# A gated graph layer: folding the message weights into x ahead of the sum over the adjacency matrix

### Which function is being tuned?

```python
def layer(states, adj, W_msg, b_msg, W_ih, W_hh, b_ih, b_hh):   # states = x: 8192 x 128, adj: 8192 x 8192
    agg = adj @ states
    msg = relu(agg @ W_msg.T + b_msg)
    gi = msg @ W_ih.T + b_ih          # split into i_r, i_z, i_n
    gh = states @ W_hh.T + b_hh       # split into h_r, h_z, h_n
    r, z = sigmoid(i_r + h_r), sigmoid(i_z + h_z)
    n = tanh(i_n + r * h_n)
    return (1 - z) * n + z * states
out = layernorm(x + layer(x, ...))    # over the 128 columns, no scale or shift
```

### What was edited?

x is multiplied by the message weights once, before tile 0: TensorE transposes the 64 blocks of x (`turn_x`), ScalarE copies them to `turned`, TensorE multiplies each by the transposed message weights in fp32 (`fold_x`), and the product is split into `x_high`, `x_low` and `x_whole` in place of x. The sum over adj is then the message before bias and ReLU, so the product per tile and its copy go. The second chunk waits for x to have been transposed. The other weights are loaded after that chunk, turned in the middle of tile 0, and the warm-up products go. The last tile's result goes out in two stores instead of four. The diff, cut:

```diff
@@ -150,15 +143,15 @@
-        staged = turned[:, RING - 1, :, :].rearrange("p b (k d) -> p (b k) d", d=D)
-        w_rows = staged[:, 0:7, :]
-        bias_rows = staged[0:7, 7, :]
+        w_rows = work.rearrange("p a (k d) -> p (a k) d", d=D)
+        bias_rows = w_rows[0:7, 7, :]
         w_msg_t = sb("w_msg_t", [P, D])
...
         end_rows = (ps_m, ps_z)
 
-        W_IR, W_IZ, W_IN, W_HR, W_HZ, W_HN = range(6)
+        W_IR, W_IZ, W_IN, W_HR, W_HZ, W_HN, W_MSG = range(7)
...
-                sp.wait_ge(x_low_done_pool, QUARTERS)
+            def await_turned():
+                sp.wait_ge(x_turned, PIECES)
 
             def load_chunk(t, q):
                 slot = q % RAW
@@ -272,25 +264,21 @@
...
+            sp.dma_start(w_rows[:, W_MSG, :], w_msg).then_inc(w_msg_in, 16)
+            for q in range(QUARTERS):
+                load_x(q)
             load_half(0)
             load_half(1)
-            await_split()
+            await_turned()
             load_chunk(0, 1)
             load_rows(0)
+            sp.dma_start(w_rows[:, 0:3, :], w_ih.rearrange("(k e) d -> e k d", e=P)).then_inc(w_in, 16)
+            sp.dma_start(bias_rows[1:4, :], b_ih.rearrange("(k e) -> k e", e=P)).then_inc(w_in, 16)
             for q in range(RAW, CHUNKS):
                 next_chunk(0, q)
             for q in range(CHUNKS):
@@ -305,28 +293,23 @@
                     if q == 0:
                         load_rows(t)
             store(TILES - 2)
-            store_quads()
-            sp.wait_ge(stored, 16 * (TILES - 1 + QUADS))
+            store_pair()
+            sp.wait_ge(stored, 16 * (TILES - 1 + 2))
...
-            def split_x(q):
-
-                ve.wait_ge(x_in[q], 16 * QUADS)
...
+            def split_low(s):
+
+                ps = fold_banks[s % FOLD_BANKS]
+                q, k = divmod(s, PER)
+                ve.wait_ge(x_high_done, s + 1)
+                nc.vector.tensor_tensor(x_low[:, s, :], ps[:, 0:SPLIT * D], x_high[:, s, :].bitcast(fp32), ALU.subtract)
+                if k == PER - 1:
+                    nc.vector.tensor_tensor(x_low_last[:, q, :], ps[:, SPLIT * D:], x_high_last[:, q, :].bitcast(fp32),
+                                            ALU.subtract).then_inc(x_done, 1)
+                else:
+                    nc.vector.tensor_copy(x_whole[:, q, k, :], ps[:, SPLIT * D:]).then_inc(x_done, 1)
...
-                if first and s == RING - 1:
-                    ve.wait_ge(warmed, 1)
+                if first and s < RING:
+                    ve.wait_ge(x_folded, PER * (s + 1))
...
-                if s == 6:
+                if s == 5:
                     ve.wait_ge(msg_high_done, u + 1)
                     nc.vector.tensor_tensor(msg_low[:, :], ps_m[:, :], msg_high[:, :].bitcast(fp32),
                                             ALU.subtract).then_inc(msg_done, 1)
...
-                for c in range(HALVES):
-                    ve.wait_ge(msg_mm, TILES + c)
-                    nc.vector.tensor_scalar(agg[:, part(c)], end_msg[c][:, part(c)], bias[:, B_MSG:B_MSG + 1], 0.0,
+                ve.wait_ge(piece_used, PIECES * TILES)
+                for c in range(HALVES):
+                    nc.vector.tensor_scalar(agg[:, part(c)], sums[1][:, part(c)], bias[:, B_MSG:B_MSG + 1], 0.0,
                                             ALU.add, ALU.max).then_inc(relu_done, 1)
...
             nc.vector.memset(zero[:, :], 0.0).then_inc(consts_done, 1)
             nc.vector.memset(four_eps[:, :], 4 * EPS).then_inc(consts_done, 1)
             nc.vector.memset(minus_half[:, :], -0.5).then_inc(consts_done, 1)
-            for q in range(QUARTERS):
-                split_x(q)
-            prepare_weights()
+            for s in range(2 * PER):
+                split_low(s)
             for s in range(PIECES):
                 turn(0, s, True)
                 lows(0, s, True)
+                if s == 1:
+                    for k in range(8, 11):
+                        split_low(k)
+                if s == 2:
+                    for k in range(11, 15):
+                        split_low(k)
+                if s == 3:
+                    split_low(15)
+                if s == 10:
+                    prepare_weights()
                 early(0, s)
...
+            def copy_turned(q):
+
+                for k in range(PER):
+                    s = q * PER + k
+                    act.wait_ge(x_turned, s + 1)
+                    nc.scalar.activation(turned[:, q, k, :], turned_banks[s % 2][:, :], ACT.Copy).then_inc(xt_done, 1)
+
+            def split_high(q):
+
+                for k in range(PER):
+                    s = q * PER + k
+                    ps = fold_banks[s % FOLD_BANKS]
+                    act.wait_ge(x_folded, s + 1)
+                    if k == PER - 1:
+                        nc.scalar.activation(x_high_last[:, q, :], ps[:, SPLIT * D:], ACT.Copy)
+                    nc.scalar.activation(x_high[:, s, :], ps[:, 0:SPLIT * D], ACT.Copy).then_inc(x_high_done, 1)
+
+            def prepare_weights():
+                act.wait_ge(w_turned, 1)
+                nc.scalar.activation(w_high[:, 0:3, :].rearrange("p k d -> p (k d)"), ps_h[:, 0:3 * D],
+                                     ACT.Copy).then_inc(w_high_done, 1)
+                nc.scalar.activation(w_high[:, 3:6, :].rearrange("p k d -> p (k d)"), ps_m[:, 0:3 * D],
+                                     ACT.Copy).then_inc(w_high_done, 1)
+                nc.scalar.activation(bias[:, :], ps_m[:, 3 * D:3 * D + 7], ACT.Copy).then_inc(w_done, 1)
+                nc.scalar.activation(half_each[:, :], ps_m[:, 3 * D:3 * D + 7], ACT.Copy,
+                                     scale=0.5).then_inc(w_done, 1)
...
             def gru(u, s, odd):
                 if s == 2:
-                    copy_agg(u, odd)
+                    act.wait_ge(piece_used, PIECES * (u + 1))
+                    if not isinstance(u, int) or u:
+                        act.wait_ge(normed, QUADS * u)
+                    nc.scalar.activation(ps_m[:, :], sums[odd][:, :], ACT.Relu,
+                                         bias=bias[:, B_MSG:B_MSG + 1]).then_inc(relu_done, 1)
-                if s == 4:
-                    act.wait_ge(msg_mm, u + 1)
-                    nc.scalar.activation(ps_m[:, :], ps_m[:, :], ACT.Relu,
-                                         bias=bias[:, B_MSG:B_MSG + 1]).then_inc(relu_done, 1)
+                if s == 3:
                     act.wait_ge(relu_done, u + 1)
                     nc.scalar.activation(msg_high[:, :], ps_m[:, :], ACT.Copy).then_inc(msg_high_done, 1)
...
             def last_gru():
-                act.wait_ge(piece_used, PIECES * TILES)
-                act.wait_ge(msg_mm, LAST)
-                for c in range(HALVES):
-                    nc.scalar.activation(agg[:, part(c)], sums[1][:, part(c)], ACT.Copy).then_inc(agg_done, 1)
                 for c in range(HALVES):
                     act.wait_ge(relu_done, TILES + c)
                     nc.scalar.activation(end_high[:, part(c)], agg[:, part(c)], ACT.Copy).then_inc(msg_high_done, 1)
...
-
-            def copy_agg(u, odd):
-                act.wait_ge(piece_used, PIECES * (u + 1))
-                if not isinstance(u, int) or u:
-                    act.wait_ge(msg_mm, u)
-                nc.scalar.activation(agg, sums[odd][:, :], ACT.Copy).then_inc(agg_done, 1)
+                act.wait_ge(normed, QUADS * LAST + len(ACT_QUADS))
+                act.dma_start(out_v[LAST, :, ACT_QUADS[0]:ACT_QUADS[-1] + 1],
+                              y[:, ACT_QUADS[0]:ACT_QUADS[-1] + 1, :]).then_inc(stored, 16)
 
             load_x(0)
             load_x(1)
+            act.wait_ge(w_msg_turned, 1)
+            nc.scalar.activation(w_msg_t[:, :], sums[1][:, 0:D], ACT.Copy).then_inc(w_msg_done, 1)
+            act.wait_ge(x_in[0], 16 * QUADS)
+            load_x(2)
+            copy_turned(0)
+            act.wait_ge(x_in[1], 16 * QUADS)
+            load_x(3)
+            split_high(0)
+            copy_turned(1)
+            act.wait_ge(x_in[2], 16 * QUADS)
+            load_half(0)
+            copy_turned(2)
+            split_high(1)
+            act.wait_ge(x_in[3], 16 * QUADS)
+            load_half(1)
+            copy_turned(3)
+            load_chunk(0, 1)
             act.dma_start(bias_rows[0:1, :], b_msg.rearrange("(k e) -> k e", k=1)).then_inc(w_in, 16)
-            act.dma_start(w_rows[:, 4:7, :], w_hh.rearrange("(k e) d -> e k d", e=P)).then_inc(w_in, 16)
+            act.dma_start(w_rows[:, 3:6, :], w_hh.rearrange("(k e) d -> e k d", e=P)).then_inc(w_in, 16)
             act.dma_start(bias_rows[4:7, :], b_hh.rearrange("(k e) -> k e", e=P)).then_inc(w_in, 16)
-            load_x(2)
-            load_x(3)
-            load_half(0)
-            load_half(1)
-            act.wait_ge(w_turned, 1)
-            nc.scalar.activation(w_high[:, 0:3, :].rearrange("p k d -> p (k d)"), ps_h[:, D:4 * D],
-                                 ACT.Copy).then_inc(w_high_done, 1)
```

(157 more changed lines are left out.)

### Where does the old version spend its time?

How to read it: one execution, slowest core, us unless ns; L and a number is a source line. 1 busy time by engine, 2 the same in 40 slices (tenths; PEclk the granted TensorE clock), 3 DMA queues, 4 the chain that set the end, 5 groups by cost and what they waited for, 6 DMA issues and landing times.

```text
span 900.4 us, 12353 instructions
## 1 busy us (share of the span) xinstructions
PE 863.4 (96%) x3372; PEld 624.8 (69%) x3372; DVE 785.8 (87%) x738; ACT 615.1 (68%) x647; POOL 785.6 (87%) x330
## 2 busy tenths in 40 slices
PE   4789999999999999999999999999999999999996
PEld 2467677767777776777777777777767777777774
DVE  3698898988989898897989989898988989899793
ACT  1366767767777777777677776777767686777773
POOL 3579899888999999899998989999898998989982
PEclk9889999999999999999999999999999999999998
DMA  9999999999999999999999999999999999999920
GB/s 258 350 348 338 305 323 334 303 332 332 308 331 356 336 296 333 340 304 329 320 333 316 343 323 312 354 335 343 308 314 336 300 353 315 342 322 340 332 90 24
DMA packets 151740, 281.67 MB, mean 313 GB/s; under 512 B 5031, under 2 KB 18734, under 8 KB 151726
## 3 DMA queue, kind: packets, MB, share of 16 engines
q1 hardware_dynamic: 78454, 144.98, 50.2%
q10 hardware_dynamic: 73272, 136.52, 45.6%
HBM read 277.29 MB, written 4.19 MB: 313 GB/s over the span
## 4 chain that ended last, share of the span: by engine, by line
PE 79%; DVE 7%; POOL 6%; DMA 3%; issue 3%; ACTq 1%; ACT 0%; POOLq 0%; DVEq 0%
PE ps_odd L794 9%; PE ps_even L794 9%; PE ps_odd L782 9%; PE ps_odd L783 9%; PE ps_even L782 9%; PE ps_even L783 9%; PE ps_odd L777 8%; PE ps_even L777 8%; POOL low L700 6%; DVE turned L348 4%; DMA raw<-in_adj 2%; PE ps_m L834 1%; DVE low L356 1%; DMA raw<-in_x 1%; PE ps_n L801 1%
## 5 line engine op out<-in xcount | busy, mean ns | idle before, releaser
L700 POOL TENSOR_TENSOR low<-turned,high 128x1536 fp32r<-128x1536 f32 (+1 forms) x256 | 754.3, 2965 | 84.1 <-PE ps_odd L794 33.0
L348 DVE STREAM_TRANSPOSE turned<-raw 128x2048 f32<-128x2048 f32 x256 | 581.7, 2291 | 84.2 <-DMA raw<-in_adj 80.0
L545 ACT ACTIVATE high<-turned 128x1536 fp32r<-128x1536 f32 (+1 forms) x256 | 408.5, 1596 | 182.1 <-POOL low L700 102.0
L782 PE MATMUL ps_even<-high,x_low 128*128 128x512 f32 x384 | 194.7, 507 | 0.6 <-ACT high L545 0.6
L782 PE MATMUL ps_odd<-high,x_low 128*128 128x512 f32 x384 | 193.5, 504 | 0.0
L555 ACT ACTIVATE ps_high<-high 128x512 f32<-128x512 f32 x192 | 115.5, 601 | 68.6 <-DVE low L356 65.5
L783 PE MATMUL ps_even<-high,x_high 128*128 128x512 f32 x384 | 152.4, 397 | 0.0
L783 PE MATMUL ps_odd<-high,x_high 128*128 128x512 f32 x384 | 150.9, 393 | 0.0
L356 DVE TENSOR_TENSOR low<-turned,ps_high 128x512 fp32r<-128x512 f32 x192 | 124.6, 649 | 2.7 <-PE ps_odd L794 1.9
L794 PE MATMUL ps_odd<-low,x_high 128*128 128x512 f32 x384 | 109.2, 392 | 0.2 <-POOL low L700 0.2
L794 PE MATMUL ps_even<-low,x_high 128*128 128x512 f32 x384 | 109.3, 393 | 0.0
(11 more groups left out here) (145 smaller groups left out, 601.7 us busy)
## 6 DMA issues: line engine op xcount, KB each, us to landing
raw<-in_adj SPq DMA_DIRECT2D x126, 1024.0 KB, 12.6
raw<-in_adj ACTq DMA_DIRECT2D x126, 1024.0 KB, 13.4
rows<-in_x SPq DMA_DIRECT2D x16, 256.0 KB, 10.3
out<-work SPq DMA_DIRECT2D x15, 256.0 KB, 9.4
raw<-in_x SPq DMA_DIRECT2D x8, 256.0 KB, 9.2
raw<-in_x ACTq DMA_DIRECT2D x8, 256.0 KB, 10.2
raw<-in_adj ACTq DMA_DIRECT2D x4, 512.0 KB, 13.6
raw<-in_adj SPq DMA_DIRECT2D x4, 512.0 KB, 13.3
```

What stands on the lines that cost most here:

```text
L348: nc.vector.transpose(dst, src).then_inc(piece_turned, 1)
L545: nc.scalar.activation(highs[s % HALVES][:, 0:n * ROWS], turned[:, s % RING, 0:n, :].rearrange("p b r -> p (b r)"), ACT.Copy).then_inc(hig ...
L700: nc.gpsimd.tensor_tensor(lows_of[s % HALVES][:, 0:n], turned[:, s % RING, :, :].rearrange("p b r -> p (b r)")[:, 0:n], highs[s % HALVES][ ...
L782: nc.tensor.matmul(ps[:, :], x_block(x_low, x_low_last, s, b), rhs, start=False, stop=False)
```

### What were the times without the change?

| what | value |
|---|---|
| time, median of 3 runs | 903.09 us (900.75 to 904.58) |
| profiled execution: its own time, its span | 902.19 us, 900.4 us |
| busy: PE, DVE, POOL, ACT | 863.4 (96%), 785.8 (87%), 785.6 (87%), 615.1 us (68%) |
| HBM read and written | 281.5 MB, 313 GB/s over the span |
| the chain that ended last | PE 79%, DVE 7%, POOL 6%, DMA 3%, issue 3% |

### Faster or slower?

The kernel now needs 2.0% more time.

The changed kernel takes 920.21 us (median of 4 runs, 918.86 to 923.81) against 903.84 us of the kernel before beside it: the ratio of the runs is 1.0199, with a 95% interval of 1.0169 to 1.0229 (the two medians alone give 1.0181). The forecast was 894 us.

A forecast was written before the change was run, and what follows sets the result against it. TensorE was taken to bound the steady part, with the DMA about full. From 903 us, 11 for the tiles' message products and 2 for the last tile came off, 4 for the new head went on: 894 us, range 885 to 903.

The forecast's parts named there:

- TensorE bounds the steady part: Tiles from 100 to 154 us: TensorE busy for all 54.00 us, VectorE 48.10, GpSimd 50.05, DMA about full at 327 GB/s.
- 11 of the 12.9 us of products would show: Tiles 1 to 15: dropping the message product frees 12.9 us of TensorE's path, of which 11 us were counted.
- The price of the product: In each tile: the fp32 message product, two passes, takes 0.86 us of the chain.
- The discount for a full DMA: Tiles 1 to 15: with the DMA near its limit, 11 us of the 12.9 us were counted as gain.
- an old wait for data hides most of the fold, which leaves 4 us: Head: the wait for the second chunk hides most of the new work; 4 us charged.
- The passes of the products cost what was said: Head: 192 passes ahead of tile 0, 38 us at about 0.2 us apart, 21 us at 0.11 us each.
- the end of the fold was put at 36 us: Head: starting from about 8 us with x still landing, the fold should end near 36 us.
- The wait was also read as longer than it was: Old head: second chunk asked for at 25.6 us, landed after 19.09 us, its first turn put at 47.00 us.
- the last tile gives 2 us: Last tile: message products (0.67 us) and a copy ahead (0.39 us) go with their hand-offs, 2 us gained.
- The prediction's own way to end slower: Slow fold (38 us plus hand-offs), tile 0 16 us late, DMA eating half the per-tile gain: about 911 us; slower overall, 0.10.

### Why was the prediction wrong?

The main cause: adjacency loads set the pace of this kernel's tiles before the change and after it, so no gain shows from the TensorE time that the change takes away, and the new head, with the fold of x in it, breaks the stream of loads at the start, which is never made up. With the product of every tile left out and the head as it was, the kernel took 903.11 us against 901.77 (ratio 0.9996, interval 0.9961 to 1.0031). With the head of the old kernel only held back, so that the third chunk was asked for at 50.4 us instead of 37.5 and TensorE began tile 0 at 47.8 us instead of 28.95, it took 914.09 us against 902.38. The change as a whole made 920.21 us of 903.84; 15.0 us of this stood at the end of tile 0. Either of the two, the pace of the loads or the late head, is enough by itself to lose the gain: with half of the bytes per chunk, where TensorE does set the pace, the tiles of the change gave back 13.6 us and its head cost 14.4.

- **That TensorE bounds the steady part: wrong, and the step that failed first.** It rested on TensorE being busy for 54.00 of 54.00 us between 100 and 154 us of the old kernel. In the same stretch the DMA share was 1.00. With half of the bytes per chunk the tiles of the kernel before came every 52.20 us instead of 52.99, so TensorE had 0.8 us of slack in each tile, of which its idle time showed less than half (3.6 us in the 573 of the middle, 0.3 us in a tile). The Trainium skill (Perfetto Trace Analysis, Identifying the Most-Contended Engine) says that the busy share of matmuls is no good measure of how near TensorE is to its limit; the trace agrees, 99.4% busy with loads that held it back.
- **That 11 of the 12.9 us of products would show: no gain did.** The price of the product, 0.86 us in a tile, was near: with half loads in both kernels the changed one was 0.91 us faster per tile (51.29 against 52.20 us). But with full loads a tile took 53.15 us instead of 52.99. The discount for a full DMA should have been the whole gain: in the middle of the old kernel (573 us) VectorE waited 26 times for a chunk to land, 45.1 us in all, though TensorE was idle for 3.6 us only. After the change TensorE waits instead: over the whole run 20.6 us for a VectorE step (the making of `low`) that stands behind such turns, where it was 6.9 us.
- **That an old wait for data hides most of the fold, which leaves 4 us: tile 0 came 15.0 us late.** The passes of the products cost what was said (eight in 0.89 us, 0.11 us each, in the fold's dense part; the transposes took 0.17 us each, four in 0.67), but the end of the fold was put at 36 us and was at 47.5. VectorE's splits stood behind turns that waited for adjacency data until 32.8 us, and ScalarE stood 9 us in the issue of loads. The wait was also read as longer than it was. The old kernel's second chunk was first turned at 44.76 us and not at 47.00, and while it was loading the engines worked on the first chunk: VectorE stood idle for it for 6.7 us and TensorE for 3.9, not for the 19 us of the load. More to the point, the wait for data was not free time: in it the DMA moved 351 GB/s, against 298 in the same 30 us (20 to 50 us) after the change. With VectorE's splits of the folded x put ahead of its first turn, and three weight loads moved from ScalarE's queue to GpSimd's, the fold ended at 35.5 us, near the 36 predicted, and the kernel still took 915.94 us against 902.38. The charge should have been made in bytes that are late: 44 GB/s less over the first 100 us are 4.4 MB, or 13.5 us at the 327 GB/s of the middle, and tile 0 was 15.0 us late. The same count gives 9.8 us for the old kernel held back (286 GB/s instead of 318; 10.9 us late) and 12.2 us for the change with the splits first (278 GB/s; 14.2 us late).
- **That the last tile gives 2 us: it gave 0.7.** From the last rounding of a turned state to the end it is 26.9 us instead of 27.6.
- **The prediction's own way to end slower** (911 us) had tile 0 starting near 50 us; TensorE did start it at 47.4 us, but not for slow passes, and half of the product's gain was still counted. It came closer than the forecast, with another cause.

What stays open: the change is about 5 us slower than the kernel that was only held back (16.4 against 11.7 us above the kernel before), and with the three weight loads on GpSimd's queue 4 us of that seem to go (915.76 us), but the intervals overlap. A head that folds x and keeps the loads running was not tried, so which part of the new head delays the loads is argued from the traces and not shown. Nor do the runs with half of the bytes tell what in a load sets the pace, the rate of the DMA or the moment at which a slot of `raw` comes free: a smaller load shortens both. In the old kernel the DMA did run dry at times, as here, where the next chunk was asked for at 319.03 us:

```profile
319.00:320.00 1.00, 1.00 (x6) 0.83 (x5) 0.44 (x1) 0.46 (x1) 1.00 (x1) 1.00 0.02 4
```

### What carries over to other kernels?

When two resources both look full in one stretch of a profile, count work taken from one as worth nothing until the other is shown to have slack; loading half of the bytes, with the rest of the program as it is, tells in one run which of them sets the pace and how far the next limit is away (here 0.8 us in 53). In a kernel paced by a stream of loads, count work added at the start by the bytes that come late, not by the time of the engines: here the time by which tile 0 came late was paid in full at the end. A wait for data early in the trace is not by itself a gap to fill: look at what the DMA moves in it.

### What did the runs show of the hardware that was not expected?

- Issue of a load can hold an engine for long. Behind two 1 MB loads the three small weight loads held ScalarE for 1.27, 4.34 and 2.49 us, and a bias load held SyncE for 6.56 us.
- With half of the bytes per load the landing of one took a median of 6.5 us instead of 12.6 on SyncE's queue, and 8.9 instead of 13.4 on ScalarE's.
- The DMA share did not go with the bytes: in the middle of the old kernel it was 1.00 at 327 GB/s, and with half of the bytes per chunk 0.72 at 170 GB/s. In the head of the old kernel (20 to 50 us) it was 1.08 at 351 GB/s, so 1.00 was not the most that the DMA could move.
- The runs of the kernel before and of the one without the product scatter over about 9 and 12 us (898.82 to 907.56, and 896.78 to 908.85); with half loads four runs lie within 1.2 us (891.67 to 892.86).
